# Attention loop of a routed feed-forward kernel: steps of two head pairs, jobs of the batch re-placed, variance by bn_aggr

**Profile.** How to read it: one execution, slowest core, us unless ns; L and a number is a source line. 1 busy time by engine, 2 the same in 40 slices (tenths; PEclk the granted TensorE clock), 3 DMA queues, 4 the chain that set the end, 5 groups by cost and what they waited for, 6 DMA issues and landing times.

```text
span 820.0 us, 18238 instructions
## 1 busy us (share of the span) xinstructions
PE 760.7 (93%) x5674; PEld 572.6 (70%) x5674; DVE 582.7 (71%) x1700; ACT 590.3 (72%) x1854; POOL 471.6 (58%) x397
## 2 busy tenths in 40 slices
PE   5864979999999999999999999999999999998794
PEld 3833946777777777777777777777777777776384
DVE  6751528568787787878787877877888787857362
ACT  3651318879788888887888888797978888886231
POOL 4773524655656566656565757565666566565243
PEclk8575999999999999999999999999999999999897
DMA  8951510000000000000000000000000000000130
GB/s 237 327 179 57 174 50 6 3 7 2 28 2 26 2 26 0 26 1 23 0 23 8 12 6 10 7 11 8 10 9 7 9 1 9 2 9 1 53 91 26
DMA packets 38051, 30.48 MB, mean 37 GB/s; under 512 B 4539, under 2 KB 34958, under 8 KB 37985
## 3 DMA queue, kind: packets, MB, share of 16 engines
q1 hardware_dynamic: 32448, 23.14, 9.8%
q0 software_dynamic: 4096, 5.94, 2.2%
q10 hardware_dynamic: 1440, 0.69, 0.3%
HBM read 15.41 MB, written 18.97 MB: 42 GB/s over the span
## 4 chain that ended last, share of the span: by engine, by line
PE 54%; issue 16%; POOL 16%; DVE 7%; DMA 3%; ACT 2%; ACTq 1%; POOLq 0%; DVEq 0%; SPq 0%
PE SC L1101 10%; PE Z L1123 9%; PE PT L1021 7%; POOL shared L639 7%; PE PJ L1005 4%; POOL zl L625 4%; POOL disp L353 3%; PE Z L1035 3%; PE PJ L1043 2%; PE PJ L1006 2%; PE PJ L1007 2%; PE PJ L1044 2%; PE PJ L1045 2%; ACT shared L721 1%; PE PJ L414 1%
## 5 line engine op out<-in xcount | busy, mean ns | idle before, releaser
L639 POOL TENSOR_TENSOR shared<-shared,rsum 128x1024 f32<-128x1024 f32 x128 | 243.0, 1898 | 232.3 <-DVE rsum L877 190.9
L721 ACT ACTIVATE shared<-SC,nbias 128x256 f32<-128x256 f32 x512 | 236.9, 473 | 0.0
L868 DVE TENSOR_REDUCE nbias<-SC 128x2 f32<-128x512 f32 x256 | 164.4, 683 | 88.9 <-PE SC L1101 88.9
L1021 PE MATMUL PT<-ident,shared 128*128 128x128 f32 x1024 | 148.0, 274 | 2.6 <-POOL shared L639 2.6
L1101 PE MATMUL SC<-QK 64*128 64x256 f32 x1024 | 145.2, 402 | 0.8 <-ACT shared L721 0.8
L1123 PE MATMUL Z<-X 128*64 128x256 f32 x1024 | 138.8, 392 | 0.2 <-ACT zf L736 0.2
L1021 PEld LDWEIGHTS PT<-ident,shared 128*128 128x128 f32 x1024 | 117.3, 142 | 3.7 <-POOL shared L639 3.7
L721 ACT ACTIVATION_READ_ACCUMULATOR shared<-SC,nbias 128x1 f32 x512 | 105.7, 206 | 0.0
L716 ACT ACTIVATE QK<-PJ 128x512 f32<-128x512 f32 x128 | 76.5, 598 | 39.7 <-PE PJ L1007 39.7
L1101 PEld LDWEIGHTS SC<-QK 64*128 64x128 f32 x1024 | 88.2, 186 | 23.3 <-issue 1.3
L625 POOL TENSOR_TENSOR zl<-zf,zh 128x256 fp32r<-128x256 f32 x128 | 93.5, 731 | 6.8 <-ACT zf L736 6.7
(11 more groups left out here) (175 smaller groups left out, 1557.7 us busy)
## 6 DMA issues: line engine op xcount, KB each, us to landing
disp<-empty SPq DMA_DIRECT2D x8, 516.0 KB, 6.8
wqk<-disp SPq DMA_DIRECT2D x12, 258.0 KB, 2.9
X<-in_x_dram SPq DMA_DIRECT2D x4, 512.0 KB, 6.9
ewo<-in_wo_dram SPq DMA_DIRECT2D x8, 256.0 KB, 8.3
x_dram<-shared SPq DMA_DIRECT2D x4, 512.0 KB, 7.4
X<-in_wi_dram SPq DMA_DIRECT2D x8, 256.0 KB, 5.6
shared<-x_dram SPq DMA_DIRECT2D x16, 128.0 KB, 2.1
out_dram<-r_row SPq DMA_DIRECT2D x16, 128.0 KB, 1.8
```

The source lines that it names most:

```text
L639: nc.gpsimd.tensor_tensor(v, v, bc(rsum[q][:], SEQ), ALU.mult).then_inc(prob_ready, 1)
L721: ins = nc.scalar.activation(prob[p % 4][:, h, c, :], SC[p % 2][h][:, c * SEQ:(c + 1) * SEQ], ACT.Exp, bias=nbias[p % 4][:, k:k + 1], accu ...
L868: nc.vector.tensor_reduce(nbias[p % 4][:, 2 * h:2 * h + 2], SC[p % 2][h][:].rearrange("p (c k) -> p c k", c=2), AX.X, ALU.max, negate=True ...
L1021: ins = nc.tensor.transpose(PT[h][:, j * SEQ + c * P:j * SEQ + (c + 1) * P], prob[tp % 4][:, h, c, j * P:(j + 1) * P], ident[:])
```

**Timings so far.**

| what | value |
|---|---|
| median of the timed runs | 822.39 us |
| profiled execution | 822.5 us, span 820.0 us |
| granted TensorE clock, mean | 0.957 |
| PE busy | 760.7 us (93%) |
| DVE busy | 582.7 us (71%) |
| ACT busy | 590.3 us (72%) |
| POOL busy | 471.6 us (58%) |
| 200 to 300 us: PE, DVE, ACT, POOL busy | 99.55, 80.14, 83.48, 62.05 us |
| 740 to 780 us: PE, DVE, ACT, POOL busy | 31.56, 21.34, 16.83, 16.98 us |
| one batch (two loads of x1: 419.59 and 459.38 us) | 39.8 us |
| one maxima instruction (DVE) | 683 ns |
| one copy of a 128x512 projection (ACT) / of PT (DVE) | 598 / 680 ns |
| one normalisation of a pair's probabilities (POOL) | 1898 ns |

**Computes.**

```python
x = x + 0.5 * ffn(layernorm(x))      # 8 experts, top-1, capacity 256 per group
x = x + attn(layernorm(x))           # 16 heads of 64
x = x + 0.5 * ffn(layernorm(x))

# attn(y) = y + softmax(q k^T / 8) v  w_o,  with q, k, v = y w_q, y w_k, y w_v for each head
# ffn(y): tokens = layernorm(y) * gamma + beta; logits = tokens @ gate.T
#   top1 = argmax; rank = number of earlier tokens of that expert; keep = rank < 256
#   out = y + softmax weight * keep * (gelu(tokens @ wi[top1]) @ wo[top1])
```

**Patch.** The loop goes in steps of two head pairs (four per batch). TensorE's order in a step is: scores of both pairs, Z of the step two before (both pairs, one 512-column bank), projection of the next step's first pair, transposes of the last step's first pair, V of the whole step (six matmuls, into the first scores bank, once its exponentials are done), the jobs of the batch (into the third scores bank, once its exponentials are done), projection of the next step's second pair, transposes of the last step's second pair. VectorE copies every second projection, which ScalarE did; ScalarE reads the logits, which VectorE did; Z copies, zl and V copies take two pairs at once. The jobs of a batch have new places: the routing of batch b-2 has its statistics and normalisation in step 0 of batch b, transposes in step 1, logits in 2, choice, ranks and final chain in 3; ya of batch b+1 is normalised and transposed in step 1, where x1y of batch b is made too. The seven small VectorE instructions that made mean and variance (all three layer norms) become one bn_aggr per tile and the addition of epsilon. The core of the diff:

```diff
+def route_var(dve, f, i):
+    r, s, n = rt[f], R[f], rt[f].n
+    mv, vars_ = r("mv", i), r("vars", i)
+    for j in range(n):
+        ins = nc.vector.bn_aggr(mv[:, j, :], r("st", i)[:, j, :])
+    ins.then_inc(s["stats"], 1)
+    dve.wait_ge(s["stats"], i + 1)
+    nc.vector.tensor_scalar(vars_[:, 0:n], mv[:, :, 1], EPS, None, ALU.add).then_inc(s["vare"], 1)
+    dve.wait_ge(s["vare"], i + 1)
+    nc.vector.scalar_tensor_tensor(vars_[:, n:2 * n], vars_[:, 0:n], EPS, mv[:, :, 1], ALU.mult,
                                    ALU.add).then_inc(s["var_ready"], 1)
...
+VPS = SC[0][0]
+MB = SC[1][0]
+HALF = MB[:, 0:SEQ]
+RIGHT = MB[:, SEQ:2 * SEQ]
+LOGITS = RIGHT[:, 0:BT * NE].rearrange("p (n e) -> p n e", e=NE)
+RANKS = RIGHT[:, BT * NE:(2 * BT + 1) * NE].rearrange("p (n e) -> p n e", e=NE)
+O_LAST = SC[1][1][:, 0:SEQ]
...
+    def z_low(b, s):
+        pool.wait_ge(z_ready, step_of(b, s) + 1)
+        both = slice(2 * s, 2 * s + 2)
+        nc.gpsimd.tensor_tensor(zl[:, both, :].rearrange("p a q -> p (a q)"), zf[s % 2][:],
+                                zh[:, both, :].rearrange("p a q -> p (a q)").bitcast(F32),
+                                ALU.subtract).then_inc(z_lo, 1)
     def batch(b, par):
+        for s in range(NS):
+            zb, zs = steps_back(b, s, 2)
+            if valid(b):
+                normalise(b, 2 * s)
+            if s == 0 and valid(b - 2):
+                route_rstd(pool, 1, b - 2)
+            if valid(b):
+                normalise(b, 2 * s + 1)
+            if s == 0 and valid(b + 1):
+                prep_rstd(b + 1)
+            if s == 3 and valid(b - 2):
                 pool.wait_ge(R[1]["x_done"], b - 1)
                 pool.wait_ge(R[1]["dest_ready"], b - 1)
+            if valid(zb):
+                z_low(zb, zs)
+            if s == 3 and valid(b - 2):
                 route_scatter(pool, 1, 0)
...
     def batch(b, par):
+        for s in range(NS):
+            nb, ns = next_step(b, s)
+            tb, ts = steps_back(b, s, 1)
+            zb, zs = steps_back(b, s, 2)
+            if valid(b):
+                for i in range(2):
+                    for h in range(2):
+                        exps(b, 2 * s + i, h)
+            if valid(nb):
+                qk_part(nb, 2 * ns)
+            if s == 3 and valid(b - 2):
+                route_exp(1, b - 2)
+            if valid(tb):
+                probT_even(tb, 2 * ts)
+            if valid(b):
+                act.wait_ge(v_ps, step_of(b, s) + 1)
+                nc.scalar.activation(V[:, :, s * SEQ:(s + 1) * SEQ],
+                                     VPS[:].rearrange("p (t c) -> p t c", t=BT), ACT.Copy).then_inc(v_ready, 1)
             if valid(zb):
+                z_high(zb, zs)
+            if s == 1 and valid(b - 2):
+                route_tT(1, b - 2, [RIGHT], SEQ)
+            if s == 1 and valid(b + 1):
+                prep_hi(b + 1, 1 - par)
+            if s == 2 and valid(b - 1):
                 act.wait_ge(o_ps, b)
+            if s == 2 and valid(b - 2):
+                copy_logits(b - 2)
+            if s == 2 and valid(b - 1):
                 nc.scalar.activation(oT.rearrange("p t d -> p (t d)"), o_bank(b), ACT.Copy) \
                     .then_inc(oT_ready, 1)
             if valid(tb):
+                probT_even(tb, 2 * ts + 1)
+            if s == 1 and valid(b - 2):
+                residual(1, b - 2, x2)
...
     def batch(b, par):
+        for s in range(NS):
+            nb, ns = next_step(b, s)
+            tb, ts = steps_back(b, s, 1)
             if valid(b):
+                maxima(b, 2 * s)
+                maxima(b, 2 * s + 1)
+                inverse_sums(b, 2 * s)
+            if s == 0 and valid(b - 2):
+                route_stats(dve, 1, b - 2, x2)
+            if s == 0 and valid(b + 1):
+                prep_stats(b + 1, 1 - par)
+            if s == 1 and valid(b):
+                prep_x1y(b, par)
+            if s == 1 and valid(b + 1):
+                prep_norm(b + 1, 1 - par)
+            if s == 3 and valid(b - 2):
+                route_pick(dve, 1, b - 2)
+            if s == 0 and valid(b - 2):
+                dve.wait_ge(R[1]["first"], b - 1)
+            if valid(b):
+                inverse_sums(b, 2 * s + 1)
+            if s == 0 and valid(b - 2):
+                route_var(dve, 1, b - 2)
+            if s == 0 and valid(b + 1):
+                dve.wait_ge(c_stats, b + 2)
+            if valid(tb):
+                probT_odd(tb, 2 * ts)
+            if s == 0 and valid(b + 1):
+                prep_var(b + 1)
+            if s == 3 and valid(b - 1):
+                add_attention(b - 1, 1 - par)
+            if s == 3 and valid(b - 2):
+                read_ranks(dve, 1, b - 2, RANKS)
+            if valid(nb):
+                qk_part(nb, 2 * ns + 1)
+            if s == 1 and valid(b + 1):
+                prep_lo(b + 1, 1 - par)
+            if valid(tb):
+                probT_odd(tb, 2 * ts + 1)
+            if s == 0 and valid(b - 2):
+                route_norm(dve, 1, b - 2, x2, tokid[:, seq(b - 2)])
+            if s == 3 and valid(b - 2):
                 route_final(dve, 1, b - 2)
...
+    def pe_v(b, s, par):
+        part = slice(s * SEQ, (s + 1) * SEQ)
+        for j in range(BT):
+            t = slice(j * P, (j + 1) * P)
+            o = VPS[:, j * SEQ:(j + 1) * SEQ]
+            nc.tensor.matmul(o, yTh[par][:, t], wvh[:, part], start=True, stop=False)
+            nc.tensor.matmul(o, yTh[par][:, t], wvl[:, part], start=False, stop=False)
+            ins = nc.tensor.matmul(o, yTl[par][:, t], wvh[:, part], start=False, stop=True)
+        ins.then_inc(v_ps, 1)
+    def pe_z(b, s):
+        k = step_of(b, s)
+        pe.wait_ge(pT_even, at(b, 2 * s) + 2)
+        pe.wait_ge(pT_odd, at(b, 2 * s) + 2)
+        pe.wait_ge(v_ready, k + 1)
+        if not is_step0(b, s):
+            pe.wait_ge(z_ready, k)
+        for i in range(2):
+            p = 2 * s + i
+            for j in range(2):
+                for h in range(2):
+                    ins = nc.tensor.matmul(
+                        Z[DK * h:DK * h + DK, i * SEQ:(i + 1) * SEQ],
+                        V[:, j, (2 * p + h) * DK:(2 * p + h + 1) * DK],
+                        probT[i][h][:, j, :], start=j == 0, stop=j == 1)
+        ins.then_inc(z_ps, 1)
...
+    def middle(b, s, par):
+        if s == 1 and valid(b + 1):
+            pe_yT(b + 1)
+            left.append(("yT", 1))
+        if s == 1 and valid(b - 2):
+            pe.wait_ge(R[1]["tok_done"], b - 1)
             for j in range(BT):
+                ins = nc.tensor.transpose(RIGHT[:, j * P:(j + 1) * P], rt[1]("row", 0)[:, j, 0:D], ident[:])
             ins.then_inc(R[1]["tT_ps"], 1)
+            left.append(("tT", -2))
+        if s == 2 and valid(b - 2):
+            pe.wait_ge(R[1]["tT_ready"], b - 1)
             for j in range(BT):
+                ins = nc.tensor.matmul(LOGITS[:, j, :], rt[1]("tokT", 0)[:, j, :], gateT[:],
                                        start=True, stop=True)
             ins.then_inc(R[1]["logit_ps"], 1)
+            left.append(("logit", -2))
+        if s == 2 and valid(b) and valid(b - 1):
+            pe.wait_ge(z_lo, step_of(b - 1, NS))
+            pe_o(b, range(NPAIR)).then_inc(o_ps, 1)
+            left.append(("o", -1))
+        if s == 3 and valid(b - 2):
+            pe.wait_ge(R[1]["hot_ready"], b - 1)
+            pe_ranks(1, 0, RANKS).then_inc(R[1]["rank_ps"], 1)
+            left.append(("rank", -2))
+        if s == 3 and valid(b - 1):
+            pe.wait_ge(oT_ready, b)
+            for c in range(BT):
+                ins = nc.tensor.transpose(MB[:, c * P:(c + 1) * P], oT[:, c, :], ident[:])
+            ins.then_inc(o_back_ps, 1)
+            left.append(("o_back", -1))
+    def last_o(s):
+        if s == 1:
+            pe.wait_ge(z_lo, step_of(NB - 1, NS - 1))
+            pe_o(NB, range(NPAIR - 2))
+        if s == 2:
+            pe.wait_ge(z_lo, step_of(NB - 1, NS))
+            pe_o(NB, range(NPAIR - 2, NPAIR)).then_inc(o_ps, 1)
     def batch(b, par):
+        for s in range(NS):
+            nb, ns = next_step(b, s)
+            tb, ts = steps_back(b, s, 1)
+            zb, zs = steps_back(b, s, 2)
+            g = at(b, 2 * s)
+            if valid(b):
+                for i in range(2):
+                    pe.wait_ge(qk_ready, g + i + 1)
+                    if not is_step0(b, s):
+                        pe.wait_ge(exp_done, 2 * (g + i) - 2)
+                    if i == 0 and not is_step0(b, s):
+                        pe.wait_ge(v_ready, step_of(b, s))
+                    if i == 1:
+                        wait_mb_free(b)
+                    pe_scores(b, 2 * s + i)
+            if valid(zb):
+                pe_z(zb, zs)
             if valid(nb):
+                pe_qk(nb, 2 * ns, par if ns else 1 - par)
+            if valid(tb):
+                pe_transpose_probs(tb, 2 * ts)
             if valid(b):
+                pe.wait_ge(exp_done, 2 * g + 1)
```

(159 more changed lines are left out.)

233 lines of the change are left out of this document (27 added, 206 removed).

**Outcome.** Slower: a run takes 4.4% more time than it did.

The changed kernel takes 858.02 us (median of 4 runs, 856.32 to 863.99), the kernel before 822.55 us beside it; the ratio is 1.044, with a 95% interval from 1.039 to 1.049. It is slower by 35 us, outside the range from 782 to 845. The profiled execution of the changed kernel is the slowest of its four runs (863.99 us), so its stretches are up to 0.7% longer than those of the median run.

What follows compares the result with a forecast made beforehand. The prediction took TensorE to bound the attention loop. It set 20 to 45 us of closed gaps against 15 to 40 us of waits and some 5 us for the last batch's routing, and gave 813 us, range 782 to 845.

Steps and rivals of the forecast that it cites:

- TensorE bounds the kernel: Attention loop, 200 to 700 us: TensorE busy over 99 of every 100 us at full clock, a batch taking 39.8 us.
- merging groups closes gaps: Attention loop: half as many V and Z groups save 0.3 to 0.7 us per step, 20 to 45 us in 16 batches.
- VectorE's load hardly changes: Attention loop, per batch: VectorE gains 2.7 us of projection copies and loses about 3 us of small variance operations.
- TensorE would wait 1 to 3 us for ya: Transposes of normalised ya: TensorE waits 1 to 3 us per batch; with the expert choice 15 to 40 us in all.
- up to 1 us for the expert choice: Routing's pick in the attention loop: TensorE waits up to 1 us per batch, counted within the 15 to 40 us.
- The end of the kernel: Routing of the last batch, all in the last two passes, adds some 5 us.
- The other side: Attention loop: waits reach 4 us per batch, only 1.5 us of gaps saved, 850 us; chance of slower by over 0.5% 0.36.

**Why the prediction was wrong.**

A step is two head pairs, four to a batch; the maxima are the row maxima of the scores, which the exponentials need; ya is the normalised input of the attention, and x1y the sum of that input and ya.

The main cause of the 35 us: TensorE, which hardly waited in the loop before (0.1 us per batch), now waits 4.9 us per batch for work that hangs on VectorE, and its clock sinks to 0.96 behind the waits, about 1.9 us more per batch. That is 6.8 us against the 3.5 us that the denser step gives back, 3.3 us more in every batch of the steady loop (43.1 against 39.8). Putting x1y behind ya and writing out the hardware loop, which touches neither the step nor its banks, took away 33 of the 35 us (858.0 to 825.0). So the place of x1y and the branch make the slowdown. That kernel is still 6.1 us slower than the kernel before with its loop written out too (819.0), and still waits 3.5 us per batch; whether pairing the heads makes these waits is open.

- **That TensorE bounds the kernel and that merging groups closes gaps** was right, and the size was too small. The prediction allowed 0.3 to 0.7 us per step, from half as many V and Z groups; an undisturbed step of two pairs measures 7.88 us against 8.80 before, 0.92 less. Nearly half of that (0.44) comes in the projections and transposes, whose groups are as many as before. 7.88 us are 0.119 for each of the 66 matmuls, which the prediction itself took for the time without gaps (0.11 to 0.12). Over 16 batches that would have been 59 us.
- **That VectorE's load hardly changes** was right: 356.4 us busy of 500 in a period of 43.1 make 30.8 us per batch, against 401.4 of 500 in 39.8, 31.9, before. But the load decides nothing; what does is when the maxima come.
- **That TensorE would wait 1 to 3 us for ya and up to 1 us for the expert choice** was right: 18.3 and 8.7 us in 11.6 batches, 1.6 and 0.75 each. The reason given, an x1y that is held up beside GpSimd's multiplication, was seen: 1.92 us beside 1.98. It is not all of it. With x1y moved away, ya's own two instructions fell beside the multiplication and took 2.26 us instead of 0.60, and with the loop written out too the wait for ya was still 17.7 us, against 24.4 with x1y in front. The choice is late for a like reason: its 128x16 subtraction took 1.92 us beside a multiplication of 1.90. The Trainium skill, page "SBUF — State Buffer", section "Who interferes with whom", describes a port pair that one of the two engines holds for a whole instruction; a tensor_scalar that ends with the other engine's instruction agrees.
- **The step that failed: it priced a late VectorE only where TensorE takes VectorE's own result.** More than half of the waits, 30.0 of 57.0 us, come in a batch's first step, and 26.8 of them come through a third engine. The routing chain stands between the last copy of a batch and the maxima of the next batch's first step (maxima 1.4 us late, and 4.1 at the branch), the exponentials wait for the maxima, ScalarE's copy of the projection stands behind the exponentials of two pairs, and TensorE waits for that copy and for V's bank: 19.4 and 7.4 us in 11.6 batches, together 2.3 us per batch, none of it in the sum.
- **The branch of the hardware loop was left out.** It was hidden before, because VectorE had 2.3 us of idle time ahead of a batch's first scores, and the profile puts that down to a wait for them. The change puts the routing chain right in front of the branch and the maxima right behind it. Then 2.8 us of it show on every pass: writing the loop out gave 18.8 us, against 3.7 in the kernel before.
- **The clock was taken as fixed at full speed.** With TensorE busy 2.31 of 6 us, the next 6 us had a clock of 0.56, and the whole loop 0.96. A wait can thus cost more than its length: when the waits went from 4.9 to 3.5 us per batch the period fell by 3.4.
- **The end of the kernel, some 5 us more**, was about right: 6.5 us.
- **The sum did not give the forecast.** Its terms' middles are 32 us saved (20 to 45), 27.5 of waits (15 to 40) and 5 at the end, which makes 823 us and not 813. And waits of 1 to 3 and up to 1 us per batch are up to 64 us in 16 batches, not 40.
- **The other side pointed the right way, but its number does not follow from its terms.** The prediction's case of 4 us of waits against 1.5 saved came to 850 us; its own terms, over 16 batches and with the 5 us at the end, make 867. Measured were 4.9 of waits and 1.9 of clock against 3.5 saved, in ten batches of the steady loop; the others lost little.

bn_aggr shows no part in it: alone in the kernel before, both without loop, it gave 817.6 us against 819.0. What stays open: whether the remaining 3.5 us of waits per batch can go without moving the maxima of another step. The one try, with the routing chain behind the maxima and the scatter ahead of GpSimd's other work, removed the waits of the first step but held the maxima of the second back behind GpSimd: waits rose to 6.4 us per batch, the clock fell to 0.92, and the kernel took 892.8 us.

**To carry to other kernels.**

When gaps are taken out of the bounding engine, ask of every engine whether it still has what the first engine needs at the earlier time, and follow each chain through third engines; a share of busy time of 70 to 80% does not answer it. In an in-order queue, short jobs without a deadline belong behind the job that others wait for, and the branch of a hardware loop belongs where each engine is idle anyway. A new wait of TensorE may cost more than its length, because the clock may follow it down: it did at 4.9 us of waits per batch, and not at 3.5. And look at what moves into the place of a job that was moved: here ya came to lie beside the multiplication that had held x1y.

**What the hardware showed that was not expected.**

- A branch back of a hardware loop held VectorE for 2.8 to 3.1 us with nothing to wait for. It cost 3.1 us per pass of two batches where the routing chain stood right ahead of it and the maxima right behind (18.8 us for six passes), and 0.6 us where it fell into idle time (3.7 us for six).
- An instruction of VectorE on 128x2 numbers took 1.86 us beside a multiplication on GpSimd of 1.89 us, and another 1.95 us beside two GpSimd instructions of 0.69 and 1.25 us; others of that size took 0.15 to 0.17 us.
- The order of matmul groups is worth more than their number of gaps suggests: the same 66 matmul instructions of two head pairs took 8.80 us one pair at a time and 7.88 us when merged. Which boundaries cost what was not measured by itself.
